# One split of a tile over two steps instead of one, on GpSimd

## The edit

The LATE table has the splits of tiles 8 to 15 in two steps, `split_a` in the step where the whole split stood and `split_b` in the step after it. The move of each tile stands one step later than before, except that of tile 8, which stays in step 8. Nothing else is changed.

```diff
-    6: (("split_a", 8), ("split_b", 8)),
+    6: (("split_a", 8),),
+    7: (("split_b", 8),),
     8: (("move", 8),),
-    9: (("split_a", 9), ("split_b", 9)),
-    10: (("move", 9),),
-    11: (("split_a", 10), ("split_b", 10)),
-    12: (("move", 10), ("experts_in", 0)),
-    13: (("split_a", 11), ("split_b", 11)),
-    14: (("move", 11),),
-    15: (("split_a", 12), ("split_b", 12)),
-    16: (("move", 12),),
-    17: (("split_a", 13), ("split_b", 13)),
-    18: (("move", 13),),
-    19: (("split_a", 14), ("split_b", 14)),
-    20: (("move", 14),),
-    21: (("split_a", 15), ("split_b", 15)),
-    22: (("move", 15),),
+    9: (("split_a", 9),),
+    10: (("split_b", 9),),
+    11: (("move", 9), ("split_a", 10)),
+    12: (("split_b", 10), ("experts_in", 0)),
+    13: (("move", 10), ("split_a", 11)),
+    14: (("split_b", 11),),
+    15: (("move", 11), ("split_a", 12)),
+    16: (("split_b", 12),),
+    17: (("move", 12), ("split_a", 13)),
+    18: (("split_b", 13),),
+    19: (("move", 13), ("split_a", 14)),
+    20: (("split_b", 14),),
+    21: (("move", 14), ("split_a", 15)),
+    22: (("split_b", 15),),
+    23: (("move", 15),),
```

## The computation

```python
x = x + attn(layernorm(x))            # 16 heads of 8 channels, rope on q and k
x = x + xattn(layernorm(x), ctx, ctx) # 16 heads of 8 channels, with biases
x = x + ffn(layernorm(x))             # softmax of 8 logits, top 2, gated experts

# attn, per head
attn = softmax(einsum('bhnd,bhmd->bhnm', q, k) * 8 ** -0.5)
out  = einsum('bhnm,bhmd->bhnd', attn, v)
```

## Where the time went without the edit

| | before |
|---|---|
| time, median of 3 | 251.27 us (251.26 to 252.28) |
| the profiled execution | 252.3 us, span 250.5 us |
| PE busy | 201.3 us, 80% |
| DVE busy | 181.4 us, 72% |
| POOL busy | 157.7 us, 63% |
| ACT busy | 127.5 us, 51% |
| chain that ended last, by engine | PE 31%, DVE 28%, POOL 25%, issue 10% |
| mean granted TensorE clock | 0.926 |

### Profiler output for the unedited kernel

How to read it: one execution, slowest core, us unless ns; L and a number is a source line. 1 busy time by engine, 2 the same in 40 slices (tenths; PEclk the granted TensorE clock), 3 DMA queues, 4 the chain that set the end, 5 groups by cost and what they waited for, 6 DMA issues and landing times.

```text
span 250.5 us, 7071 instructions
## 1 busy us (share of the span) xinstructions
PE 201.3 (80%) x2502; PEld 123.4 (49%) x2502; DVE 181.4 (72%) x488; ACT 127.5 (51%) x281; POOL 157.7 (63%) x333
## 2 busy tenths in 40 slices
PE   7798568568888988878978989889897798675991
PEld 2544234455565754655545666567665453232340
DVE  5799637764778888768768788897954787558562
ACT  2215000144667676675775766675766266222272
POOL 6676960889563857687697688644442178730675
PEclk9999968975999999999999999999997999877597
DMA  6555440254204513416413513400000001000001
GB/s 164 145 152 154 129 113 0 57 158 116 59 7 128 130 40 96 129 48 170 126 49 88 132 29 105 130 5 6 5 7 0 3 0 42 21 25 0 21 22 43
DMA packets 23081, 17.87 MB, mean 71 GB/s; under 512 B 3485, under 2 KB 22534, under 8 KB 23046
## 3 DMA queue, kind: packets, MB, share of 16 engines
q1 hardware_dynamic: 22518, 17.15, 25.8%
q10 hardware_dynamic: 528, 0.26, 0.4%
HBM read 3.41 MB, written 1.05 MB: 18 GB/s over the span
## 4 chain that ended last, share of the span: by engine, by line
PE 31%; DVE 28%; POOL 25%; issue 10%; ACT 3%; DMA 2%; POOLq 0%; ACTq 0%; DVEq 0%
DVE smax L989 12%; PE ps_x L616 6%; PE ps_pair L522 5%; POOL rest L1148 4%; PE ps_single L558 4%; POOL part L1155 3%; DVE xh L950 3%; PE ps_single L581 3%; PE ps_pair L560 3%; POOL rstd L1104 3%; DVE stats L849 3%; POOL part L1145 2%; POOL two L1167 2%; POOL part L1153 2%; PE ps_y L672 2%
## 5 line engine op out<-in xcount | busy, mean ns | idle before, releaser
L989 DVE TENSOR_REDUCE smax<-ps_single 128x4 f32<-128x512 f32 x122 | 78.3, 684 | 15.9 <-PE ps_single L581 15.7
L795 ACT ACTIVATE probs<-ps_pair 128x1024 f32<-128x1024 f32 x64 | 65.5, 1023 | 17.8 <-PE ps_pair L599 16.8
L616 PE MATMUL ps_x<-probs,vpad 128*32 128x128 f32 x1024 | 36.0, 283 | 2.1 <-ACT vself L789 2.1
L581 PE MATMUL ps_single<-kst,qst 62*128 62x128 bf16 x488 | 25.0, 221 | 14.9 <-DVE smax L989 14.9
L616 PEld LDWEIGHTS ps_x<-probs,vpad 128*32 128x32 f32 x1024 | 27.0, 112 | 6.4 <-ACT probs L795 2.1
L581 PEld LDWEIGHTS ps_single<-kst,qst 62*128 62x128 bf16 x488 | 15.1, 95 | 27.3 <-DVE smax L989 19.3
L599 PE MATMUL ps_pair<-qst,kst 64*128 64x128 bf16 x512 | 26.3, 222 | 0.0
L871 DVE TENSOR_SCALAR xh<-hid,moments,rstd 128x128 f32<-128x128 f32 x32 | 12.3, 383 | 17.0 <-POOL rstd L1104 16.5
L558 PE MATMUL ps_single<-experts_s,vself 128*128 128x512 f32 x32 | 20.2, 719 | 2.8 <-DVE acc L978 2.8
L522 PE MATMUL ps_pair<-xt,wt 128*128 128x512 f32 x32 | 19.2, 754 | 3.1 <-ACT xt L709 3.1
L1102 POOL TENSOR_SCALAR rvar<-moments 128x1 f32<-128x1 f32 x32 | 7.1, 222 | 22.9 <-DVE moments L861 22.9
(11 more groups left out here) (139 smaller groups left out, 381.7 us busy)
## 6 DMA issues: line engine op xcount, KB each, us to landing
kst<-part SPq DMA_DIRECT2D x48, 128.0 KB, 2.5
qst<-part SPq DMA_DIRECT2D x48, 128.0 KB, 2.5
qst<-shift_t SPq DMA_DIRECT2D x64, 4.0 KB
out<-hid SPq DMA_DIRECT2D x8, 128.0 KB, 1.8
hid<-in_x SPq DMA_DIRECT2D x1, 768.0 KB, 6.6
experts_s<-in_L_ffn_expert_weights SPq DMA_DIRECT2D x1, 512.0 KB, 4.3
hid<-in_x ACTq DMA_DIRECT2D x1, 256.0 KB, 3.8
constants_s<-in_constants SPq DMA_DIRECT2D x1, 192.0 KB, 3.2
```

Source lines behind the costliest of these rows:

```text
L581: ins = pe.matmul(banks[a][:, N * p:N * p + N], qst[rows, ring, GB * half + p, cols], kst[rows, ring, GB * half + p, cols], start=True, st ...
L616: last = pe.matmul(ps_x[32 * j:32 * j + 32, N * a:N * a + N], vpad[u % 2][:, 4 * a + j, 32 * s:32 * s + 32], probs[u % 2][:, j // 2, a, (2 ...
L795: nc.scalar.activation(probs[u % 2][:, half, :, :, :].rearrange("m a p n -> m (a p n)"), ps[:, :, :].rearrange("m k n -> m (k n)"), ACT.Ex ...
L989: nc.vector.tensor_reduce(smax[u % 2][:, a, GB * half:GB * half + GB], ps[:, :].rearrange("n (p m) -> n p m", p=GB), AX.X, ALU.max).then_i ...
```

## Expected

The prediction took GpSimd's order of work to bound the kernel where the change acts, with TensorE next. Seven pairs at 0.65 us give 4.6 us: 251.3 - 4.6 = 246.7 us, range 243.8 to 249.6.

## Timing with the edit

Slower: a run takes 1.6% more time than it did.

The changed kernel took 258.27 us (median of 4 runs, 254.74 to 259.37) against 251.78 us for the kernel before in the same runs (251.26 to 255.0). The ratio is 1.0161, 95% interval 1.0092 to 1.023: slower by 1.6%. The profiled execution of the changed kernel took 258.63 us, so the 6.3 us between the two spans are more than the 1.6%, which is some 4 us.

What follows compares the result with a forecast made beforehand.

Steps and rivals of the forecast that it cites:

- GpSimd's queue sets the pace: Where the change acts, GpSimd's work order sets the pace; VectorE idles 17.0 us before the 32 xh, 16.5 on rstd.
- the stall: xh waits about 1.15 us for rstd in the pair from 105.75 us; with rstd 1.9 us earlier this should vanish.
- A half split in every step just fits.: GpSimd work of the step receiving the second half: about 3.9 us, against steps of 4.7 us, or 3.9 without splits.
- The rival that the prediction named: No margin on GpSimd, xh waits every step, twice 0.7 us instead of once 1.15: 253.1 us; slower by over 0.5%, chance 0.05.
- The gain per pair of steps is 0.4 to 0.9 us: A pair of steps gains some 0.4 to 0.9 us of the 1.15 us stall before TensorE's own order binds.
- the 0.65 forecast: Gain of 0.65 us per pair of steps, taken for some seven pairs in tiles 8 to 15.
- the 4.6 that was summed: Total gain: some seven pairs of steps at 0.65 us each give 4.6 us.
- The 0.9 of the forecast: Upper end of the gain per pair of steps before TensorE's own order binds, 0.9 us.
- the 0.4: Lower end of the gain per pair of steps before TensorE's own order binds, 0.4 us.
- The moves go later by a step, but they still precede their first use by two steps.: Tile moves, a step later, were claimed to still come two steps ahead of first use; no time was given.

## Review

### Why the prediction was wrong

Main cause, stated outright: the change also puts seven moves, of tiles 9 to 15, a step later, and q tiles 9, 11, 13 and 15 then reach the stack after the scores that read them are due. TensorE waits 0.8 + 1.9 + 2.1 + 2.8 = 7.6 us in the profiled execution, and runs at half clock after three of these waits. With the splits left whole and only the moves late, the kernel took 258.87 us (ratio to before 1.0139, interval 1.0042 to 1.0236); with the splits in halves and the moves a step earlier it took 249.66 us (ratio 0.976, interval 0.9686 to 0.9834). The kernel before took 252.43 us beside both.

Where the time went, by the timelines: the columns are us from the transposes of one step to those of a later one (PE `ps_y<-constants_s,ot`).

| steps | before | changed | halves, early moves | whole, late moves |
|---|---|---|---|---|
| 8 to 14 | 27.52 | 26.54 | 25.97 | 28.93 |
| 14 to 16 | 9.47 | 9.47 | 10.25 | 9.64 |
| 16 to 18 | 9.79 | 12.39 | 8.30 | 13.24 |
| 18 to 20 | 8.63 | 8.44 | 8.82 | 8.23 |
| 20 to 22 | 8.93 | 13.33 | 9.88 | 13.44 |
| 22 to 24 | 8.62 | 7.84 | 7.83 | 7.84 |
| 24 to 26 | 7.84 | 12.08 | 8.31 | 9.95 |
| sum | 80.80 | 90.09 | 79.36 | 91.27 |

The three pairs of steps with the long waits lose 2.60 + 4.40 + 4.24 = 11.2 us in the changed kernel, of which the waits are 1.9 + 2.1 + 2.8 = 6.8; the rest, 4.4 us, is put down to the lower clock, less what the halves gained there. TensorE's granted clock was 0.72, 0.74 and 0.86 over these pairs of steps, and 1.00 in the kernel before. The last row shows the two parts apart. Windows of the changed kernel and of the one with whole splits and late moves over these two steps:

```profile
166.95:179.03 12.08, 8.56 (x144) 6.20 (x143) 7.62 (x21) 5.75 (x13) 3.85 (x12) 0.86 0.23 58
```

```profile
171.10:181.05 9.95, 7.08 (x144) 5.10 (x143) 7.60 (x21) 5.75 (x13) 3.81 (x12) 1.00 0.27 71
```

With the clock at 1.00 throughout, 9.95 is 7.84 plus the wait of 2.13 us; at a mean of 0.86 it is 7.84 plus 2.79 and another 1.45 us. The changed kernel was 9.3 us behind over the 18 steps and ended 6.3 us behind: it was 0.8 us ahead at step 8, and had 2.2 us less behind step 26.

Point by point:

- **GpSimd's queue sets the pace, and xh (the batch that VectorE normalises) waits for rstd behind a whole split.** Right. The idle time ahead of xh fell from 17.0 us to 8.6 in the changed kernel and to 9.5 with halves and early moves. With late moves alone, the splits whole, it was 13.9, so a part of the fall to 8.6 is not the halves' doing. Where the change acts, the stall all but vanished. VectorE's groups from 89 to 160 us, first the kernel before, then the one with halves and early moves:

```profile
L871 DVE TENSOR_SCALAR xh<-hid,moments,rstd 128x128 f32<-128x128 f32 x15 | 5.2, 345 | 9.0 <-POOL rstd L1104 8.7
```

```profile
L872 DVE TENSOR_SCALAR xh<-hid,moments,rstd 128x128 f32<-128x128 f32 x15 | 5.2, 345 | 1.4 <-POOL rstd L1105 0.9
```

- **A half split in every step just fits.** Right. Had it not, the kernel with halves and early moves would be slow as well; it took 249.66 us. The rival that the prediction named, xh waiting in every step, did not come about (1.4 us over 15 of them); it had the sign of the result, for a reason that is not the cause.
- **The gain per pair of steps is 0.4 to 0.9 us, as TensorE binds next.** Near, and best read with the moves early. Steps 8 to 14 have no wait for a copy there and the clock is at 1.00 in both windows, first the kernel before, then the one with halves and early moves:

```profile
89.74:117.26 27.52, 22.92 (x423) 14.97 (x423) 22.07 (x56) 17.88 (x35) 19.31 (x45) 1.00 0.41 107
```

```profile
89.08:115.05 25.97, 22.85 (x423) 14.97 (x423) 22.00 (x56) 18.15 (x35) 20.33 (x47) 1.00 0.30 76
```

  Equal work in 1.55 us less, 0.5 us per pair against the 0.65 forecast. By the table that kernel gains 1.55 + 1.49 + 0.79 = 3.8 us in its three stretches without a late copy that got shorter, near the 4.6 that was summed, and gives back 0.78 + 0.19 + 0.95 + 0.47 = 2.4 in the other four. By the medians it gained 2.8 us. That TensorE binds next shows in the same stretch from 89 to 160 us: VectorE idled 9.0 - 1.4 = 7.6 us less ahead of xh, but 7.5 us instead of 4.4 ahead of its maxima, for TensorE's scores. The 0.9 of the forecast is what TensorE left idle in one pair, 9.38 - 8.52; the 0.4 comes from no row, and the other pair left 9.47 - 7.41 = 2.1.
- **"The moves go later by a step, but they still precede their first use by two steps."** This is the step that failed, and with it the sign. It counted steps of the table and not time. A move at step 15 for scores at step 17 does not start when step 15 starts: it started at 122.40 us, behind that step's shift rows, and step 17's scores were due at 127.28, which is 4.9 us. The sixth issue of a move starts 3.2 us after the first, and its copy lands at least 2.4 us after that start, so 5.6 us are the least it needs. Here the last copy took 3.5 us to land, and it became 6.7. Of the four waits, 7.6 us, such slow last copies made an estimated 1.1 us for tile 11 (3.5 instead of 2.4) and 1.8 for tile 15 (4.2 instead of 2.4); the other 4.7 us would be there without them. The trace of the kernel before had what this takes: 128 KB copies on SyncE's queue, six per tile, 2.5 us to landing in the page, and 3.81 us for six issues in the timeline of the queue. Nothing was worked out from them; the spare time of the moves was never put in us. In the kernel before, tile 11's move began at 119.50 us, its last issue at 122.7, and no copy took over 3.3 us to land, so it stood by 126.0 for scores due at 129.27 - 0.22 = 129.05: 3.1 us to spare. For tile 13 it was some 1.7 (last issue at 142.0, up to 4.2 us to landing, scores at 147.92). A step is 4.7 us.

On the wait ahead of the move, the Trainium skill, "DMA: Bandwidth & Descriptors", section "Anatomy of one DMA — SWDGE (gpsimd) path", says that a semaphore wait of a DMA happens on the sequencer that issues it. The trace agrees: the move whose terms stood at 120.24 us was issued at 122.40, directly behind two copies that had to wait for ScalarE.

What stays open: by the medians the kernel with early moves is 2.8 us ahead of before, and the one with tiles 13 and 15 whole 4.9 us. For the first, the spans of the two profiled executions differ by 3.2 us: 0.7 ahead of step 8, 1.4 in the table, 1.1 behind step 26. What lies outside the table, and how far the granted clock of a run sets it, was not taken apart. That the waits bring on the slow matmuls is argued from their order in time; no run took the clock's part away by itself.

### What to carry to other kernels

A later slot for a transfer is a change of its own, even where it only follows its producer: take the time from where its issue can start (behind everything on the same queue, with the waits of those) to where its reader is due, and set against it, in us, the time to the start of the last issue and the slowest landing. When long work on an engine is cut into halves, only the halves need to move; keep the transfer in the step of the last half, and look at what stands behind it on the queue. A missed transfer on TensorE's path can cost more than the wait, as the granted clock may be at half for some us afterwards.

### What was not expected of the hardware

TensorE's clock did not fall after every wait of the same size. After 1.92 us of idling ahead of unit 20's scores the changed kernel's clock stood at 0.50 from 130 to 135 us; after 2.13 us ahead of unit 28's scores, in the kernel with whole splits and late moves, it stayed at 1.00. After a wait of 1.25 us for shift rows, with tiles 13 and 15 split whole, it averaged 0.85 over steps 14 to 16; after one of 1.13 us at the same place, with all splits in halves, 1.00. In the kernel with only the last move late, it was low in two steps that no wait for a tile over 0.33 us precedes (windows; ahead of the first TensorE had idled 1.24 us for xh, as it does in the kernel before, ahead of the second at most 0.41 us from the step before on):

```profile
131.29:137.58 6.29, 5.67 (x71) 3.14 (x71) 3.84 (x10) 2.71 (x6) 4.21 (x9) 0.73 0.33 86
171.87:178.38 6.51, 6.10 (x81) 4.50 (x80) 3.94 (x12) 3.06 (x8) 1.95 (x6) 0.74 0.02 5
```

The same steps took 4.97 and 5.01 us in the kernel before, with the clock at 1.00. So two executions of nearly one program can differ by 1.3 to 1.5 us per such stretch, and a single profile is a weak witness for differences of that size.

The copies of 128 KB, six in a row, landed 2.4 us after the start of their issue in the median of most moves, but single ones took 3.5 and 4.2 us, in the kernel before as in the changed one.
